# Writing out VectorE's sixteen turns of an attention step in place of a loop over pairs

### What is the reference?

```python
def _adj_from_feats(Xa, W1, W2, W3):
    logits = (Xa @ W1) @ W2 @ (Xa @ W3).T / TAU
    idx = jnp.argsort(-logits, axis=1)
    vals = jnp.take_along_axis(logits, idx, axis=1)
    csum = jnp.cumsum(jax.nn.softmax(vals, axis=1), axis=1)
    k_i = jnp.sum(csum < 0.9, axis=1) + 1
    ...
    return jax.nn.softmax(jnp.where(keep, logits, -jnp.inf), axis=1)

for s in range(2):
    A = _adj_from_feats(Xa, W1, W2, W3)
    Xf = Rf @ Xf
    Xb = Rb @ Xb
    Xa = A @ Xa
    Z = Z + (Xf @ U1[s] + Xb @ U2[s] + Xa @ U3[s])
```

### What does the change do?

VectorE no longer calls `turns`; a Python loop emits its sixteen turns one after the other, with the turn's number a constant in each. The programs of TensorE and ScalarE keep their loops. The operations and their order stay.

```diff
@@ -1023,7 +1023,8 @@
             for q in range(G):
                 dve_copy(dve, 0, 0, q)
             dve_begin(dve, 0, 0)
-            turns(dve, dve_turn)
+            for k in range(NG):
+                dve_turn(dve, k, k % 2, k == 0, k == NG - 1)
             dve.drain()
             dve_settle(dve, NG - 1, 1)
             for q in range(G):
```

### What did one profiled run look like?

How to read it: one execution, slowest core, us unless ns; L and a number is a source line. 1 busy time by engine, 2 the same in 40 slices (tenths; PEclk the granted TensorE clock), 3 DMA queues, 4 the chain that set the end, 5 groups by cost and what they waited for, 6 DMA issues and landing times. The chain is left out here.

```text
span 4199.9 us, 59355 instructions
## 1 busy us (share of the span) xinstructions
PE 3120.4 (74%) x17028; PEld 2204.8 (52%) x17028; DVE 2962.7 (71%) x7586; ACT 1844.4 (44%) x1771; POOL 299.0 (7%) x167
## 2 busy tenths in 40 slices
PE   0999852777778777757399939759998988691888
PEld 0888730546556556514255525435555555571677
DVE  3444537888888888278888888988888883257533
ACT  2344416668677677144245524425455442202100
POOL 0777200000000000000000000000000000002000
PEclk9999986889888888979699979979999999895999
DMA  4999450000000000134144424424444443431576
GB/s 140 370 382 383 181 166 0 5 4 4 4 6 4 4 6 6 43 98 147 48 146 150 147 71 133 133 88 148 150 140 137 143 144 103 131 93 40 183 266 230
DMA packets 357040, 501.93 MB, mean 120 GB/s; under 512 B 28800, under 2 KB 229824, under 8 KB 356800
## 3 DMA queue, kind: packets, MB, share of 16 engines
q1 hardware_dynamic: 347584, 487.06, 34.9%
q10 hardware_dynamic: 9216, 12.59, 0.8%
HBM read 390.48 MB, written 109.05 MB: 119 GB/s over the span
## 5 line engine op out<-in xcount | busy, mean ns | idle before, releaser
L55 PE MATMUL a_ps_o<-VF,a_WT 128*128 128x256 f32 x4096 | 927.1, 381 | 0.0
L55 PEld LDWEIGHTS a_ps_o<-VF,a_WT 128*128 128x128 f32 x4096 | 778.4, 191 | 121.3
L55 PE MATMUL a_ps_s<-a_ring 128*128 128x512 f16 x3072 | 735.0, 380 | 40.0 <-DMA a_ring<-fbs_d 33.1
L519 ACT ACTIVATE a_WT<-a_ps_t 128x512 f32<-128x512 f32 x512 | 295.2, 596 | 1051.6 <-PE a_ps_t L410 1048.7
L55 PE MATMUL a_ps_l<-KH,QS 128*128 128x512 f16 x512 | 244.9, 478 | 584.5 <-DVE a_E L574 574.2
L55 PEld LDWEIGHTS a_ps_s<-a_ring 128*128 128x128 f16 x3072 | 291.8, 98 | 363.8 <-DMA a_ring<-fbs_d 64.3
L632 DVE SCALAR_TENSOR_TENSOR a_work<-a_E,a_point 128x4096 f32<-128x4096 f32 x96 | 430.1, 4480 | 39.3 <-issue 35.1
L55 PEld LDWEIGHTS a_ps_l<-KH,QS 128*128 (+1 forms) x512 | 57.7, 113 | 727.6 <-DVE a_E L574 649.6
L55 PE MATMUL sx_ps<-V,sx_hl 128*128 (+2 forms) x3072 | 348.7, 276 | 106.3 <-POOL sx_hl L1169 96.1
L410 PE MATMUL a_ps_t<-ident,a_factor 128*128 128x128 f32 x2048 | 319.9, 294 | 84.3 <-ACT a_WT L519 59.6
L55 PEld LDWEIGHTS sx_ps<-V,sx_hl 128*128 128x128 f16 x3072 | 299.7, 98 | 155.2 <-issue 97.4
(11 more groups left out here) (247 smaller groups left out, 3644.8 us busy)
## 6 DMA issues: line engine op xcount, KB each, us to landing
a_ring<-fbs_d SPq DMA_DIRECT2D x544, 256.0 KB, 3.1
sx_raw<-adj_t_in SPq DMA_DIRECT2D x128, 512.0 KB, 5.8
hl_d<-sx_hl SPq DMA_DIRECT2D x128, 512.0 KB, 5.0
a_ring<-hl_d SPq DMA_DIRECT2D x512, 128.0 KB, 2.8
sh_raw<-adj_t_in SPq DMA_DIRECT2D x128, 512.0 KB, 4.4
VF<-rows_d SPq DMA_DIRECT2D x16, 512.0 KB, 7.4
fb_d<-a_second ACTq DMA_DIRECT2D x32, 256.0 KB, 2.0
mfb_rows<-fb_d SPq DMA_DIRECT2D x32, 256.0 KB, 2.6
```

The source lines that it names most:

```text
L55: return nc.tensor.matmul(out, lhsT, rhs, start=start, stop=stop, skip_group_check=True)
L519: act.activation(WT[:, m % HC], ps_t[:, m % TS], ACT.Copy).then_inc(wT_copied, 1)
```

### How long did it take before?

| | us |
|---|---|
| median of 3 runs | 4202.05 |
| lowest, highest | 4201.91, 4205.61 |
| profiled execution: own time, span | 4201.66, 4199.9 |
| busy in the span: TensorE, VectorE, ScalarE | 3120.4, 2962.7, 1844.4 |
| busy from 1500 to 1600 us (step 0): TensorE, VectorE, ScalarE | 74.55, 89.31, 67.01 |
| busy from 3000 to 3100 us (step 1): TensorE, VectorE, ScalarE | 90.92, 85.74, 52.91 |

### Faster or slower?

| | before | after |
|---|---|---|
| median (4 runs each), us | 4203.08 | 4167.0 |
| lowest, highest | 4201.91, 4205.61 | 4163.19, 4168.89 |
| profiled execution: own time, span | 4201.66, 4199.9 | 4163.19, 4161.4 |

The account below looks back on a forecast made before the run. The prediction took VectorE to bound step 0, and TensorE and ScalarE to set step 1's turn. It summed 4202 - 23 - 2 = 4177 us but took 4179 us, range 4168 to 4199.

Parts of the forecast that it names:

- VectorE bounds step 0, and the jumps back come off whole: Step 0, ahead of L632: six jumps back at 2.8 us each, all 17 us taken off.
- the 23 us forecast for the step: Step 0's whole gain: 17 us of jumps back plus perhaps 6 us of register work.
- the register work: Step 0, issue ahead of copies and weights: 4 to 5 us saved, with the small lines perhaps 6.
- the copies' waits for TensorE: Step 0, copy of logits: short waits for TensorE that come along whenever VectorE does, leaving VectorE the bound.
- In step 1 TensorE and ScalarE set the turn, and VectorE's savings become a longer wait: Step 1, L822: the product waits 39.6 us in all for ScalarE's factors, so VectorE's savings lengthen that wait.
- Only the few turns that wait for nothing gain; I allow 2 us: Step 1: savings count only in the few turns without a wait; 2 us allowed.
- The forecast's counter-case: Step 0, rare search's branch: fifteen turns stall 2.4 us, losing 36 against 23 gained; about 4215 us; slower had chance 0.08.

### Why was the prediction right in direction and wrong in size?

The time fell from 4203.08 to 4167.0 us, by 36 us. The forecast was 4179 us, with a range down to 4168 us: the direction was right, and the gain was half as large again as forecast. The main cause of the gain is shown: VectorE no longer stands still while code is fetched after a jump. The kernel before spent 34.6 us ahead of the first pass of a turn in the twelve jumps back to the loop's top, 17.0 us of it in step 0, where every one of them counts; each of these gaps holds a packet of the instruction queue, and the written-out kernel has none of them. The rest comes mostly from step 1's code lying elsewhere.

**VectorE bounds step 0, and the jumps back come off whole: right, though the 23 us forecast for the step held by luck in part.** Step 0 shortened by 26.7 us. With one jump back a step instead of six, and the registers kept in twelve turns, step 0 gave 16.5 us, so the jumps are the bulk. By the gaps on VectorE's timeline the register work gave 6.5 us, where 6 us were forecast (2.8 us at the copies, 1.3 us at the weights, 2.5 us at the two operations behind the wait for ScalarE's sums). Two terms that the forecast left out nearly cancel. Other waits of the kind "issue" grew by 4.1 us, 2.5 us of it behind the branch around the rare search, and the copies' waits for TensorE, which were taken to move along with VectorE, shrank from 31.2 to 25.9 us. With step 0 written out, three kernels gave 23 to 27 us for it; between the lowest and the highest of them the waits for TensorE make the difference.

**In step 1 TensorE and ScalarE set the turn, and VectorE's savings become a longer wait: right.** The wait of the weights' product for ScalarE's factors grew from 86.3 to 113.7 us, while two such products stand 95.5 us apart, against 96.1 us before. A pass of 4.6 us added to each of the step's sixteen turns lengthened it by 23.4 us, what five turns cost, not 74 us.

**"Only the few turns that wait for nothing gain; I allow 2 us": this step failed, on the size.** Step 1 shortened by 12.8 us, and those few turns hold 10.5 us of it: 2.9 us in the way into the loop's first turn, 7.6 us in the three turns that take the rare further search. The forecast counted the stalls of the step as a whole, which the wait mostly swallows, and did not count those that lie in the turns without a wait: 2.4 us behind the branch in the first turn of the loop, and 2.2 us in each search turn, three operations behind the landing of its branch. Neither is a jump back. The forecast of 4179 us was also 2 us above the forecast's own sum, 4177 us, without a reason.

**Why these went is the part that the forecast did not have.** They were a matter of where the code lay. With both loops kept and 64 drains put ahead of step 1, where VectorE waits anyhow, they vanished and the kernel took 4190.65 us, 11.8 us less than before. With step 0 alone written out, and all six jumps back left in step 1, the kernel took 4167.3 us, the same as the full change. So writing out step 1 bought nothing, as far as these runs can tell, that moving its code did not.

**The forecast's counter-case was real and small.** It said that sixteen copies would make the branch around the rare search land in code not yet there in step 0 too, at 2.4 us a turn, 36 us in all. In the written-out kernel two turns of step 0 did show it, with 1.61 and 1.05 us of issue a few operations behind the branch. In the other turns the 4.5 us pass that runs ahead of the branch seems to cover the fetch: in the kernel before, three packets of the instruction queue start during one such pass (1106.52 to 1111.01 us), and no wait follows. That a second wait shows where a fetched piece ends within a few operations of the landing fits these runs, but was not tested by itself.

What the trace shows of the jump is 2.75 us without an instruction, with a packet of the instruction queue inside the gap. The Trainium skill ("Runtime: NRT & Kernel Launch", section "Instruction fetch mechanics") says that a taken branch to code outside the loaded window must wait for a DMA fetch of the target, while sequential code is fetched ahead; the trace agrees, with 34.6 us for twelve jumps back and 0.9 us at the same line in straight code. This section of the Trainium skill gives 16 KiB as the block of a refill; the packets of the queue that answers these gaps are 8 KB each (0.58 MB in 71 packets in step 0 before), so for this engine the measurement decides.

How the landing's place within a piece fixes the length of the second wait was not measured further; the runs show only that moving the code removes it. Nor was the register work given a run of its own.

### What carries over to other kernels?

Look for "issue" ahead of the first instruction of a loop body on the engine that bounds the stage: times the passes, that is what writing the loop out returned here, 17.0 us in step 0, and two long passes in place of seven short ones returned most of it. Price the turns that wait for nothing one by one, since a saving in a turn that waits for another engine is lost, while a 2 us stall in a rare turn counts in full. A stall a few operations behind a taken branch can belong to the code's place, and a change that only moves code can remove it.

### What did the runs show of the hardware that was not expected?

The second wait behind a branch was 2.1 to 2.9 us in the kernel before, at the same place in every other turn of step 1, and it was gone after moving the code by 64 instructions. In every such gap, and in every gap at a jump back, one packet of the instruction queue landed 1.3 to 1.6 us before VectorE's next operation. A jump back cost 2.75 to 3.06 us in step 0 and 2.77 to 3.30 us in step 1 of the kernel before, and up to 3.84 us in step 1 with the 64 drains put ahead of it; why it varies was not tested. A semaphore count held in a register in place of a constant cost VectorE about 0.1 us a copy: the gaps ahead of step 0's copies that are no wait for TensorE came to 6.5 us before and to 3.7 us with constants, over 30 copies of a row tile.
